# A transformer stage whose queries are rotated unscaled, with the inverse norms applied to the scores

### Which function is being tuned?

```python
q = l2norm(q) * qs                       # t / max(norm(t), 1e-12), per head
k = l2norm(k) * ksc
q = q * cos * scale + rotate_half(q) * sin * scale
k = k * cos * inv + rotate_half(k) * sin * inv
sim = einsum('bhwie,bhwje->bhwij', bq, bk2) * 8.0
sim = where(mask, -finfo.max, sim)       # 32 queries see 64 keys
out = einsum('bhwij,bhwje->bhwie', softmax(sim), bv2) @ Wo   # then a gated FFN
```

### What does the change do?

The queries are no longer multiplied by their inverse norms before the rotation; only the keys are (`scale` remains for j = 1). The scores of a query then lack the factor of its inverse norm, and the step `lower`, which subtracts each row's greatest score, multiplies the differences by it afterwards. So `lower` has three VectorE operations instead of two, in sequence. The rotation of the queries waits for the raw copy alone on GpSimd; on VectorE it follows the reduction of their squares, which now lie in A instead of B. The inverse roots have two buffers by the tile's parity. The program of the front half, the length of `lower` and the handicaps are changed to match, so that the order of all steps of the stage is drawn anew.

```diff
-FRONT = (("proj", 0), ("square", 0), ("proj", 1), ("square", 1), ("norms", 0), ("norms", 1), "root", ("scale", 0), ("rotate", 0), ("scale", 1),
+FRONT = (("proj", 0), ("square", 0), ("proj", 1), ("norms", 0), ("square", 1), ("rotate", 0), ("norms", 1), "root", ("scale", 1),
          ("turn", 0), "q_ev", ("rotate", 1), ("turn", 1), "k_ev", "v_mm", "v_ev", "v_move")
...
-... lower=(("DVE", 2.5),), ...
+... lower=(("DVE", 3.8),), ...
...
 EAGER = {
-    "out": 11.5, "lower": -1, "q_ev": 1, ("norms", 0): -2.5, ("rotate", 0): -1, "f_turn": 23.5, "o_ev": -0.5, ("scale", 1): -1,
-    ("gate", 2): 10.5, ("square", 0): 1, ("proj", 0): 1, ("gate", 1): 19, "scores": 1, "p_ev": -0.5,
+    "f_norm": -1, "out": 48, "root": -1.5, "norm": -1, "q_ev": 2, "o_ev": -0.5, ("scale", 1): -1, "x_add": -1, ("rotate", 0): -2, "sum": 0.5,
+    "f_ev": -1, "n_ev": 5, "scores": 0.5, ("norms", 0): -0.5, ("gate", 0): -1, "v_ev": 0.5,
 }
...
     if n == "rotate":
-        return dict(DVE=old(("turn", j)), POOL=here(("scale", j)))
+        return dict(DVE=old(("turn", j)) + here(("square", j)), POOL=here(("scale", 1) if j else ("square", 0)))
...
-                      inv=sb("inv", [P, 2, HEADS]), tmp=sb("tmp", [P, 2, HEADS]),
+                      inv=[sb("inv", [P, 2, HEADS]) for _ in range(2)], tmp=sb("tmp", [P, 2, HEADS]),
...
# ScalarE, step square
-                    e.activation(flat2(sl["B"], j), two, ACT.Square).then_inc(square)
+                    e.activation(flat2(sl["A"], j), two, ACT.Square).then_inc(square)
...
# GpSimd, step rotate
-                e.wait_ge(unit, nth["scale", it + (j,)])
+                if j:
+                    e.wait_ge(unit, nth["scale", it + (j,)])
+                else:
+                    e.wait_ge(raw_there, nth["square", it + (j,)])
...
# VectorE, step norms
-                    e.tensor_reduce(ss[:, j, :], B[:, j, :, :], AX.X, ALU.add).then_inc(own.up())
+                    e.tensor_reduce(ss[:, j, :], A[:, j, :, :], AX.X, ALU.add).then_inc(own.up())
...
# VectorE, step rotate
-                    e.wait_ge(unit, nth["scale", it + (j,)])
+                    e.wait_ge(raw_there, nth["square", it + (j,)])
+                    e.wait_ge(own.sem, own.n)
+                    if j:
+                        e.wait_ge(unit, nth["scale", it + (j,)])
...
# VectorE, step lower
                     e.tensor_tensor(E[:, :, :, :].rearrange("p j a k -> p a j k"), S, m[:, :, :].unsqueeze(3).to_broadcast([P, 2, PAIRS, WK]),
-                                    ALU.subtract).then_inc(lowered)
+                                    ALU.subtract).then_inc(own.up())
+                    e.wait_ge(own.sem, own.n)
+                    flat = E[:, :, :, :].rearrange("p j a k -> p (j a) k")
+                    e.tensor_tensor(flat, flat, inv[:, 0, :].unsqueeze(2).to_broadcast([P, HEADS, WK]), ALU.mult).then_inc(lowered)
```

More of the change, by code:

```diff
@@ L899 @@
     root=(("DVE", 1.95),), scale=(("DVE", 1.3),), rotate=(("DVE", 1.45), ("POOL", 3.1),), turn=(("PE", 1.78),), q_ev=(("ACT", 1.03),),
-    k_ev=(("ACT", 1.03),), v_mm=(("PE", 1.87),), v_ev=(("ACT", 1.03),), scores=(("PE", 2.05),), lower=(("DVE", 2.5),), exp=(("ACT", 1.06),),
+    k_ev=(("ACT", 1.03),), v_mm=(("PE", 1.87),), v_ev=(("ACT", 1.03),), scores=(("PE", 2.05),), lower=(("DVE", 3.8),), exp=(("ACT", 1.06),),
     p_turn=(("PE", 0.93),), p_ev=(("ACT", 1.03),), sum=(("PE", 1.48),), norm=(("DVE", 1.23),), o_turn=(("PE", 0.93),), o_ev=(("ACT", 1.03),),
@@ L1343, in dve @@
                 bk = sl["bank"]
-                raw, A, B, V, kT, ss, inv, tmp, E, m, den = (sl[n] for n in ("raw", "A", "B", "V", "kT", "ss", "inv", "tmp", "E", "m", "den"))
+                raw, A, ss, tmp, E, m, den = (sl[n] for n in ("raw", "A", "ss", "tmp", "E", "m", "den"))
+                inv = sl["inv"][t % 2] if t is not None else None
                 bb = bk + 2
```

### What does the profiler show before the change?

The page is one execution under the profiler, slowest core; times in us unless marked ns, Lnnn a source line. Parts: engine busy times, 40 slices in busy tenths (PEclk is TensorE's granted clock), DMA queues, the critical chain, the costliest instruction groups (busy, mean ns, idle before and its releaser), DMA issues. The chain is left out here.

```text
span 11206.6 us, 230654 instructions
## 1 busy us (share of the span) xinstructions
PE 9283.9 (83%) x100567; PEld 6535.0 (58%) x100567; DVE 8443.4 (75%) x11447; ACT 4719.4 (42%) x8947; POOL 3874.1 (35%) x1555
## 2 busy tenths in 40 slices
PE   5664788799999999999995888888888886999746
PEld 3442223466666666666663777777777775444315
DVE  4558688777878878888784999999999997333352
ACT  4431322455555555555553444444444442111211
POOL 0000000222222222222231888888888883000000
PEclk8775877899999999999997999999999998999867
DMA  0000000111111111111110000000000001000000
GB/s 9 1 3 0 4 0 0 40 28 36 26 27 37 26 39 27 37 26 28 25 26 20 1 1 1 1 1 1 1 1 1 1 1 23 1 0 1 4 2 8
DMA packets 124289, 144.49 MB, mean 13 GB/s; under 512 B 49659, under 2 KB 73609, under 8 KB 122508
## 3 DMA queue, kind: packets, MB, share of 16 engines
q1 hardware_dynamic: 123276, 129.72, 4.7%
HBM read 33.13 MB, written 2.10 MB: 3 GB/s over the span
## 5 line engine op out<-in xcount | busy, mean ns | idle before, releaser
L1634 POOL TENSOR_TENSOR E<-K,X 128x2048 f32<-128x2048 f32 (+9 forms) x768 | 2722.5, 3574 | 668.1 <-DVE EV L1667 345.8
L1323 POOL TENSOR_TENSOR B<-raw,rot 128x512 f32<-128x512 f32 x768 | 1147.4, 1517 | 2812.6 <-DVE raw L1361 2812.6
L1618 ACT ACTIVATE E<-E 128x512 f32<-128x512 f32 (+63 forms) x4096 | 1355.0, 407 | 1682.4 <-DVE E L1658 1682.4
L1557 PE MATMUL ps<-ident,E 128*128 128x128 f32 (+15 forms) x10240 | 1377.2, 290 | 448.4 <-ACT E L1618 447.0
L1557 PEld LDWEIGHTS ps<-ident,E 128*128 128x128 f32 (+15 forms) x10240 | 1183.3, 138 | 551.0 <-ACT E L1618 508.7
L1658 DVE TENSOR_TENSOR E<-E,ps 128x2048 f32<-128x2048 f32 (+9 forms) x768 | 1316.6, 1714 | 6.5 <-POOL E L1634 6.5
L1667 DVE TENSOR_TENSOR EV<-E,ps 128x2048 f32<-128x2048 f32 (+9 forms) x768 | 1306.5, 1701 | 0.0
L1557 PE MATMUL ps<-ident,EV 128*128 128x128 f32 (+15 forms) x10240 | 1292.6, 279 | 0.0
L1557 PEld LDWEIGHTS ps<-ident,EV 128*128 128x128 f32 (+15 forms) x10240 | 1148.9, 134 | 31.5
L108 PE MATMUL ps<-qkv,xsT 128*128 128x512 f32 (+1 forms) x3072 | 1113.5, 605 | 54.2 <-ACT kT L1287 42.0
L113 PE MATMUL ps<-ident,E 128*128 128x128 f32 x4352 | 637.2, 297 | 246.9 <-DVE E L424 198.6
(11 more groups left out here) (392 smaller groups left out, 15385.3 us busy)
## 6 DMA issues: line engine op xcount, KB each, us to landing
V<-V SPq DMA_DIRECT2D x1440, 64.0 KB, 2.1
qkv<-in_L_ffn_Wqkv SPq DMA_DIRECT2D x6, 1536.0 KB
wo<-in_L_ffn_Wo SPq DMA_DIRECT2D x6, 512.0 KB
rot<-in_rotary SPq DMA_DIRECT2D x24, 128.0 KB
wo<-in_L_attn_Wo SPq DMA_DIRECT2D x128, 4.0 KB
wd<-in_L_ffn_w_down SPq DMA_DIRECT2D x2, 1024.0 KB, 16.0
out<-x SPq DMA_DIRECT2D x1, 2048.0 KB
w<-in_L_ffn_W SPq DMA_DIRECT2D x6, 341.0 KB
```

The costliest lines, as they stand in the source:

```text
L1323: i_ = e.tensor_tensor(sl["B"][:, j, :, o:o + 32], sl["raw"][:, j, :, i:i + 32], w["rot"][:, 2 + j, t, o:o + 32].unsqueeze(1).to_broadcast ...
L1557: i = c.pe.matmul(c.ps[0:r, sl["bank"] + bank, q:q + P], by_key(buf, nk, n)[:, k, q:q + r], c.ident[:, :], start=k0 + k == 0 and q == 0, s ...
L1618: i = e.activation(E[:, k, 0:seen(k0 + k)], E[:, k, 0:seen(k0 + k)], ACT.Exp)
L1634: e.tensor_tensor(E, keys.unsqueeze(2).to_broadcast(shape), bound.unsqueeze(1).to_broadcast(shape), ALU.subtract).then_inc(differences)
```

### How fast was the old version?

| | |
|---|---|
| Median of three runs | 11,209.55 us (11,199.04 to 11,212.17) |
| Profiled execution, its time | 11,207.88 us |
| Its span in the trace | 11,206.6 us |
| TensorE matmuls, busy | 9,283.9 us (83%) |
| VectorE, busy | 8,443.4 us (75%) |
| ScalarE, busy | 4,719.4 us (42%) |
| GpSimd, busy | 3,874.1 us (35%) |
| Mean granted TensorE clock | 0.903 |

### What happened to the run time?

Change in run time: +0.42%.

The changed kernel takes 11,257.96 us, median of five runs (11,253.06 to 11,278.29), against 11,212.17 us for the kernel before in the same runs: a ratio of 1.0042, 95% interval 1.0027 to 1.0057. It is 46 us slower, where 30 us less were forecast. The profiled execution has a span of 11,256.1 us; VectorE is busy 8,573.5 us in it (before: 8,443.4), TensorE 9,309.1 us.

The account below looks back on a forecast made before the run. TensorE was taken to bound layer 1's transformer, busy 922 to 926 us of each 1,000. From 11,207 us, a direct sum of about -3 us and 28 us recovered by the new order gave 11,180 us, between 11,090 and 11,265.

Parts of the forecast that it names:

- VectorE's work stays level: Layer 1's transformer: each tile loses a query scaling of 1,446 ns and gains a multiplication of as many elements in the lowering.
- the direct sum: Layer 1's transformer: the change's effect before any gain from reordering, about -3 us, as TensorE hardly waits for the query's rotation.
- GpSimd's 3 us start earlier: Queries' rotation: no longer waiting for norms, roots and scaling, GpSimd starts its 3 us earlier; transposes lost only 13.1 us.
- Each chain has 41 us a tile: Before the queries' transposition and between scores and exponentials: a tile every 20.6 us over two sequences leaves room for 1.45 us.
- The new order recovers a fifth of the waits: Whole stage: earlier rotation lets work fill waits for keys and evictions, recovering 28 us of 140 us.
- The strongest way to the other side: VectorE's queue: longer lowering delays later norms and rotations, TensorE waits 0.3 us more a tile, 58 us; slower had 0.25.

### Why was the prediction wrong?

The prediction was 11,180 us, faster, between 11,090 and 11,265, and the kernel takes 11,258, a ratio of 1.0042 (1.0027 to 1.0057). The time lies inside the range, but that is no success of the argument: the kernel moved clearly the other way, for a reason that the prediction did not name.

**The main cause.** GpSimd's sine products run beside other VectorE operations than before, slow them, and hold them up just ahead of results that TensorE waits for. With all of GpSimd's products cut to one head of 16, the changed kernel fell by about 137 us (by the ratios), to 11,105.7 us (0.9920 of the kernel before), and the kernel before with the same cut by only 16, to 11,180.8 us. So GpSimd's products cost the changed kernel some 120 us more than the kernel before; with the cut in both, the changed one is 75 us faster instead of 46 us slower. In the changed kernel's transformer, TensorE's waits for two VectorE results, the addition to x and the hidden values, fell with the cut from 115.6 us to 5.7. Cutting the queries' products alone, the ones that the change lets start at the raw copy, took 95 of the 137 us. The rival, that TensorE waited for the products themselves, is out: with all GpSimd work kept and the transposes no longer waiting for it, the time stayed at 11,255.5 us (1.0056).

The steps of the prediction, one by one:

- *VectorE's work stays level, one operation of 1.45 us for another, so the direct sum is about -3 us.* This step failed; it put the overlap with GpSimd at nothing. The two operations are indeed alike (1.22 to 1.23 us after), but VectorE's busy time rose by 130 us, from 8,443.4 to 8,573.5. The rotations by the cosines went from 1,481 to 1,715 ns and the first operations of the inverse root from 182 to 395 and 308 ns; with GpSimd's work cut the same lines took 1,226, 180 and 182 ns. The 1.45 us of the row before already held such a loss: with GpSimd's work cut in the kernel before, its scalings took 1,226 ns and its rotations 1,218. By these means, and with two operations in the feed-forward's inverse root that went from 0.16 to 0.42 us, GpSimd cost VectorE an estimated 140 us in 3,000 before and 220 after. A sum by the mean of the row before carries that row's overlap with it, and the overlap is what the change moved.
- *GpSimd's 3 us start earlier.* The prediction asked only whether TensorE would gain by it, and gave it no price on VectorE. This is the step behind the failed sum. TensorE did not wait there before (13.1 us in 3,000 for the first products' transposes, 10.2 after), so it could win nothing, and it moved GpSimd's products beside the inverse roots and the feed-forward. One place in the timeline shows the way from cause to end: GpSimd starts two products at 3,057.16 us, two VectorE operations of 0.18 us take 0.82 and 1.19, the hidden values behind them come late, and TensorE idles 2.52 us.
- *Each chain has 41 us a tile and can take up 1.45 us.* Half wrong. In the old order the multiplication between scores and exponentials cost 0.32%: 11,234.3 us with it (1.0032), 11,196.4 without (1.0000). A chain's mean slack says nothing of an engine's fixed queue, where the key's eviction stands behind the later exponentials; TensorE's wait for it rose from 41.4 to 64.9 us in 3,000. In the new order the multiplication costs nothing clear of the noise: without it the kernel took 11,240.1 us (1.0040).
- *The new order recovers a fifth of the waits, 28 us.* It did recover what it was thought to: the wait for the key's eviction fell from 41.4 to 13.0 us in 3,000. How much of the 75 us that the changed kernel wins with GpSimd's load cut is the order, and how much the removed scaling, was not tried. The gain was lost to two new waits for VectorE, 48.4 us for the addition to x and 45.2 for the hidden values.
- *The strongest way to the other side*, the longer lowering holding back later steps, was named with 11,268 us, close to the time by luck. Its mechanism is not that of the changed kernel: left without the multiplication, it was as slow within the noise (1.0040). In the old order the longer lowering does cost, but mainly through the exponentials and the key's eviction on ScalarE, and not through later norms and rotations.

What stays open: the new order was drawn up with a length of 1.45 us for the rotation and 1.95 for the roots, and it was not tried whether an order drawn with lengths measured in the new overlap would keep the 75 us. TensorE's wait for the values' eviction, 47.2 us in 3,000, stays in every run with the new order. The trace takes it one step further, to the DMA that moves the values, for which the eviction itself waits there (56.9 us in 31 waits); why that DMA comes late in the new order stays open.

The Trainium skill, in SBUF — State Buffer, section "Who interferes with whom", says that VectorE and GpSimd share one pair of ports, that a VectorE operation with two SBUF inputs contends for it with a GpSimd operation that reads SBUF, as some `tensor_scalar` forms can, that whoever issues first holds the pair for its whole instruction while the other is blocked, and that `tensor_reduce` never contends on this chip. This trace agrees: a GpSimd product takes about 1.25 us, the slowed operations in the places shown lose 0.6 to 1.0 us each, and the reduction of the squares stays at 1,204 ns (1,197 before).

### What carries over to other kernels?

Before you let a GpSimd operation start earlier, list what VectorE will be doing then and what stands behind it in VectorE's queue; a start that nobody waits for gains nothing and can do harm. A length measured in one order is not a constant of the operation: compare the mean with the minimum of the same line, and where they differ, look for a neighbour that slows it. When an operation moves from one chain to another, ask which step stands behind it in each engine's queue, not how much slack the chain has on average.

### What did the hardware show that was not expected?

A VectorE operation's loss does not go by its size: beside GpSimd's product of 1.25 us, an operation of 0.18 us on 128x32 elements became 1.25 us in places (0.82 and 1.19 in the piece shown), and one of 1.2 us on 128x1024 elements became 2.2. Operations with an input in PSUM kept their time beside GpSimd (the subtraction of the greatest score, which overlaps a product in 125 of 192 cases before and in 30 after: 1,224 ns in both kernels). The loss is paid by both sides: a pair of GpSimd's products takes 2.5 us in some places of the timeline and 3.5 us in others, beside a rotation of VectorE.
